# Second gelu moved from step 34 to step 55 of an attention and feed-forward pipeline

## The edit

The second gelu, with the making of its high half, moves from steps 34, 44 and 46 to steps 55, 57 and 59. Its input gets a buffer of its own (pre2), and the first gelu writes gated where it wrote acts. The third block of the first layer is computed in steps 54 and 55 (it took steps 52 to 59), the fourth in steps 56 to 59 (it took 60 to 63). Six matmuls whose result nobody reads are gone from step 34. The buffer of group values is doubled, two tiles no longer share o_chan, and the order of a few transfers changes.

```diff
-    + [("max3", 0, "act", 1), ("h1_0", -1, "act", 0), ("h1_1", -1, "act", 0), ("max0", 1, "act", 1),
-       ("h1_2", -1, "act", 0), ("h1_3", -1, "act", 0)]
+    + [("max3", 0, "act", 1), ("h1_0", -1, "act", 0), ("h1_1", -1, "act", 1), ("h1_2", -1, "act", 0),
+       ("max0", 1, "act", 0), ("h1_3", -1, "act", 1)]
-H1_STEPS = [(0, 44, 4), (1, 48, 4), (2, 52, 8), (3, 60, 4)]
+H1_STEPS = [(0, 44, 4), (1, 48, 4), (2, 54, 2), (3, 56, 4)]
...
+        pre2 = sb("pre2", [P, HC, N])
-        o_group = sb("o_group", [P, N])
+        o_group = sb("o_group", [P, 2, N])
-        y_post = o_chan[:, 0, :].rearrange("p (k c) -> p k c", c=C)
+        y_post = sb("y_post", [P, NT, C])
-        proj_out = o_chan[:, 1, :]
+        proj_out = sb("proj_out", [P, N])
...
# SyncE, transfers of one pass
                 move_max(b, 1)
-                move_max(b, 2)
                 if valid(b + 2) ...: # x_in of b + 2
+                if valid(b - 3):     # store of b - 3
+                move_o(b, 0)
+                move_max(b, 2)
                 if valid(b):         # x_res of b
-                if valid(b - 3):     # store of b - 3
                 move_kq(b + 1, 0)
-                move_o(b, 0)
                 move_o(b, 1)
...
# TensorE
-                if u == 34 and valid(b - 1):
-                    stay_busy(b, "up0", 6)
-                if u >= 44 and valid(b - 1):
+                if u >= 44 and any(c[1] <= u < c[1] + c[2] for c in H1_STEPS) and valid(b - 1):
...
# ScalarE
-            def gelu(last):
+            def gelu(last, dst, src):
                 act.wait_ge(emptied["act"], last)
                 for half in (slice(0, 2), slice(2, 4)):
-                    nc.scalar.activation(acts[:, half, :], pre[:, half, :], ACT.Gelu).then_inc(gelu_done, 1)
+                    nc.scalar.activation(dst[:, half, :], src[:, half, :], ACT.Gelu).then_inc(gelu_done, 1)
-                    gelu(fill_count(b - 1, "h1_3", "act"))
+                    gelu(fill_count(b - 1, "h1_3", "act"), gated, pre)
-                if u == 34 and valid(b - 2):
-                    gelu(fill_count(b, "h2_3", "act"))
-                if u in (34, 37, 39, 41) and valid(b - 1):
-                    o = (u - 34) // 2
+                if u in (35, 37, 39, 41) and valid(b - 1):
+                    o = (u - 35) // 2
...
-                if u in (44, 46) and valid(b - 2):
-                    half = (u - 44) // 2
+                if u == 55 and valid(b - 2):
+                    if valid(b - 3):
+                        wait(act, last_lo_done, 2 * (b - 2))
+                    gelu(fill_count(b, "h2_3", "act"), acts, pre2)
+                if u in (57, 59) and valid(b - 2):
+                    half = (u - 57) // 2
                     wait(act, gelu_done, 4 * (b - 2) + 3 + half)
                     nc.scalar.activation(hid_b[:, 0, 2 * half:2 * half + 2, :], acts[:, 2 * half:2 * half + 2, :],
                                          ACT.Identity).then_inc(last_hi_done, 1)
-                if u in (47, 51, 59, 63) and valid(b - 1):
-                    o = (47, 51, 59, 63).index(u)
+                if u in (47, 51, 56, 61) and valid(b - 1):
+                    o = (47, 51, 56, 61).index(u)
                     empty(b, f"h1_{o}", pre[:, o, :], scale=sh1[:, o:o + 1])
```

More of the change, by code:

```diff
@@ L186, in build @@
         max_moved = [sem(f"max_moved{g}") for g in range(G)]
-        o_moved = sem("o_moved")
+        o_moved = [sem(f"o_moved{half}") for half in (0, 1)]
         out_stored = sem("out_stored")
@@ L329, in move_o @@
                     return
-                wait_apart(sp, (o_emptied, 4 * j + g + 1), (o_scaled, j),
-                           *([(emptied["act"], fill_count(j, "x2T", "act"))] if valid(j - 1) else []))
+                wait_apart(sp, (o_emptied, 4 * j + g + 1), (oT_split, j))
                 for i in range(4):
                     h = 4 * g + i
-                    sp.dma_start(o_chan[D * h:D * h + D], o_group[32 * i:32 * i + 2 * D, :]).then_inc(o_moved, 16)
+                    sp.dma_start(o_chan[D * h:D * h + D], o_group[32 * i:32 * i + 2 * D, g % 2, :]).then_inc(o_moved[g % 2], 16)
             def body(b):
@@ L344, in body @@
                     sp.dma_start(x_in[:], xr[b + 2]).then_inc(x_in_loaded, 16)
+                if valid(b - 3):
+                    wait_apart(sp, (out_added, b - 2))
+                    sp.dma_start(outr[b - 3], y_out[:]).then_inc(out_stored, 16)
+                move_o(b, 0)
+                move_max(b, 2)
                 if valid(b):
@@ L347, in body @@
                     sp.dma_start(x_res[:], xr[b]).then_inc(x_res_loaded, 16)
-                if valid(b - 3):
-                    wait_apart(sp, (out_added, b - 2))
-                    sp.dma_start(outr[b - 3], y_out[:]).then_inc(out_stored, 16)
                 move_kq(b + 1, 0)
-                move_o(b, 0)
                 move_o(b, 1)
@@ L375, in turn_weights, with keep_busy @@
                 last.then_inc(wT_turned, 1)
-            def keep_busy(n):
+            def keep_busy(n, bank=0):
                 for _ in range(n):
-                    nc.tensor.matmul(fill_ps[:, 0, :], qkvp[:, 0, :P], qkvp[:, 0, :], start=True, stop=True)
+                    nc.tensor.matmul(fill_ps[:, bank, :], qkvp[:, 0, :P], qkvp[:, 0, :], start=True, stop=True)
             def stay_busy(b, name, n):
@@ L392, in early @@
                 if b == -1 and u >= 40 and u % 2:
-                    keep_busy(3)
+                    if u == 41:
+                        pe.wait_ge(emptied["dve"], fill_count(b, "v", "dve"))
+                    keep_busy(3, 1)
                 if b == 0 and u % 4 == 1:
                     pe.wait_ge(w_lo, min(u // WEIGHT_STEP, TURNED) + 1)
-                    keep_busy(4)
+                    if u == 57:
+                        pe.wait_ge(emptied["act"], fill_count(b, "max3", "act"))
+                    keep_busy(4, u // 57)
                 if b == 0 and u % WEIGHT_STEP == 2:
@@ L401, in early @@
                     else:
-                        keep_busy(2)
+                        keep_busy(2, u // 57)
                 if b == 1 and 4 <= u < 30 and u % 2:
@@ L584, in empty_o @@
                 act.wait_ge(pv_done, 16 * j + 4 * g + 4)
-                wait(act, o_moved, 64 * (4 * j + g))
-                nc.scalar.activation(o_group[:], o_ps[:], ACT.Identity).then_inc(o_emptied, 1)
-            def gelu(last):
+                wait(act, o_moved[g % 2], 64 * (2 * j + g // 2))
+                nc.scalar.activation(o_group[:, g % 2, :], o_ps[:], ACT.Identity).then_inc(o_emptied, 1)
+            def gelu(last, dst, src):
                 act.wait_ge(emptied["act"], last)
                 for half in (slice(0, 2), slice(2, 4)):
-                    nc.scalar.activation(acts[:, half, :], pre[:, half, :], ACT.Gelu).then_inc(gelu_done, 1)
+                    nc.scalar.activation(dst[:, half, :], src[:, half, :], ACT.Gelu).then_inc(gelu_done, 1)
             def empty_h2(b, o):
-                empty(b, f"h2_{o}", pre[:, o, :], scale=sh2[:, o:o + 1])
+                empty(b, f"h2_{o}", pre2[:, o, :], scale=sh2[:, o:o + 1])
             def empty_maxima(b, g):
@@ L609, in other @@
                 if u == 0 and valid(b - 2):
-                    if valid(b - 3):
-                        wait(act, last_lo_done, 2 * (b - 2))
-                    gelu(fill_count(b - 1, "h1_3", "act"))
+                    gelu(fill_count(b - 1, "h1_3", "act"), gated, pre)
                 if u == 3 and valid(b - 3):
@@ L621, in other @@
                 if u == 7 and valid(b - 2):
+                    if valid(b - 3):
+                        wait(act, gelu_done, 4 * (b - 2))
                     empty_h2(b, 0)
@@ L642, in other @@
                     empty(b, "x2T", turned[:])
-                if u == 34 and valid(b - 2):
-                    gelu(fill_count(b, "h2_3", "act"))
-                if u in (34, 37, 39, 41) and valid(b - 1):
-                    o = (u - 34) // 2
-                    if u == 34 and valid(b - 2):
-                        wait(act, gelu_done, 4 * (b - 1))
+                if u in (35, 37, 39, 41) and valid(b - 1):
+                    o = (u - 35) // 2
+                    if u == 35 and valid(b - 2):
+                        wait(act, gelu_done, 4 * (b - 2) + 2)
                     empty(b, f"gate{o}", pre[:, o, :], scale=s1[:, o:o + 1])
@@ L722, in other @@
                     wait_apart(dve, (gelu_done, 4 * (b - 2) + 1))
-                    split_hi(hid_a, acts, slice(0, 2))
+                    split_hi(hid_a, gated, slice(0, 2))
                 if u == 3 and valid(b - 2):
                     dve.wait_ge(hid_hi_done, 6 * (b - 2) + 5)
-                    split_lo(hid_a, acts, slice(0, 1))
+                    split_lo(hid_a, gated, slice(0, 1))
                     wait_apart(dve, (gelu_done, 4 * (b - 2) + 2))
-                    split_hi(hid_a, acts, slice(2, 4))
-                    split_lo(hid_a, acts, slice(1, 2))
```

(7 more changed lines are left out.)

## The computation

```python
# x: (16, 512, 128), 16 heads of 8 channels; hidden width 512
x = x + layernorm(attention(layernorm(x)))      # qkv, softmax(q k / sqrt(8)) v, proj
x = x + layernorm(ffn(layernorm(x)))
def ffn(x):                                     # every product has ternary weights and a scale per output
    h = silu(x @ w1 * s1) * (x @ w2 * s2)
    h = gelu(h @ h1 * sh1)                      # first hidden layer, gelu by erf
    h = gelu(h @ h2 * sh2)                      # second hidden layer
    return h @ w3 * s3
```

## Where the time went without the edit

| what | value |
|---|---|
| median of 3 runs | 1497.65 us (1497.51 to 1498.94) |
| profiled execution, its span | 1498.16 us, 1496.3 us |
| busy share of the span: TensorE, VectorE, ScalarE, GpSimd | 93%, 74%, 67%, 33% |
| one pass, 666.00 to 751.63 us of the span | 85.63 us, TensorE busy 82.88 |
| ACT gelu (L591), mean of one, and its table load | 1051 ns, 1283 ns |
| ACT table load back to exp (L675), and one exp | 1283 ns, 599 ns |
| ACT high half hid_b (L660) / GpSimd low half (L884), mean of one | 1062 / 2412 ns |
| GpSimd value columns (L894), inverse deviation (L875 + L877), mean of one | 316 ns (four in a group), 318 + 1046 ns |
| DVE row maxima of two tiles (L825) / ACT eviction to pre (L579), mean of one | 1216 / 688 ns |
| mean granted TensorE clock | 0.978 |

### Its profile

The page is one execution under the profiler, slowest core; times in us unless marked ns, Lnnn a source line. Parts: engine busy times, 40 slices in busy tenths (PEclk is TensorE's granted clock), DMA queues, the critical chain, the costliest instruction groups (busy, mean ns, idle before and its releaser), DMA issues. The chain is left out here.

```text
span 1496.3 us, 25443 instructions
## 1 busy us (share of the span) xinstructions
PE 1391.3 (93%) x7474; PEld 705.6 (47%) x7474; DVE 1103.9 (74%) x1903; ACT 999.7 (67%) x1670; POOL 498.1 (33%) x633
## 2 busy tenths in 40 slices
PE   7989999999999999999999999999999999999775
PEld 4444444544445454444445454444545444444453
DVE  4868778787968788687878878696878878684431
ACT  0555678677677777777677777767777767767331
POOL 2102224233433423333433423343342333332223
PEclk9999999999999999999999999999999999999988
DMA  5030312112120312112030211212031211200000
GB/s 133 13 58 15 57 18 48 26 40 37 34 37 14 60 18 48 30 36 38 13 57 15 57 22 41 34 33 36 14 60 18 50 28 30 40 19 12 11 0 15
DMA packets 54325, 51.17 MB, mean 34 GB/s; under 512 B 10232, under 2 KB 36216, under 8 KB 54264
## 3 DMA queue, kind: packets, MB, share of 16 engines
q1 hardware_dynamic: 54272, 50.50, 17.8%
HBM read 11.61 MB, written 4.19 MB: 11 GB/s over the span
## 5 line engine op out<-in xcount | busy, mean ns | idle before, releaser
L825 DVE TENSOR_REDUCE maxes<-s_ps 128x2 f32<-128x1024 f32 x506 | 615.3, 1216 | 250.6 <-PE s_ps L539 249.8
L675 ACT ACTIVATE probs<-sT_ps 128x512 f32<-128x512 f32 x1024 | 556.9, 599 | 299.5 <-PE sT_ps L520 297.6
L520 PE MATMUL sT_ps<-q_rows,k_rows 26*128 26x512 f32 x1024 | 278.0, 499 | 12.6 <-ACT probs L675 9.4
L552 PE MATMUL o_ps<-probs,v_cols 128*16 128x512 f32 x2048 | 274.3, 608 | 1.6 <-ACT o_group L586 1.6
L539 PE MATMUL s_ps<-k_rows,q_rows 24*128 24x512 f32 x1012 | 254.2, 498 | 17.5 <-DVE maxes L825 13.6
L520 PEld LDWEIGHTS sT_ps<-q_rows,k_rows 26*128 26x128 f32 x1024 | 103.7, 183 | 336.0 <-issue 192.8
L420 PE MATMUL fill_ps<-hid_a,h1T 128*128 128x512 f32 x768 | 228.4, 424 | 22.6 <-DVE hid_a L713 14.2
L420 PE MATMUL fill_ps<-hid_a,h2T 128*128 128x512 f32 x768 | 229.8, 418 | 4.9 <-ACT pre L579 4.7
L420 PEld LDWEIGHTS fill_ps<-hid_a,h1T 128*128 128x128 f32 x768 | 134.2, 192 | 86.2 <-issue 33.0
L420 PEld LDWEIGHTS fill_ps<-hid_a,h2T 128*128 128x128 f32 x768 | 132.6, 190 | 50.6 <-issue 21.5
L579 ACT ACTIVATE pre<-fill_ps,sh 128x512 f32<-128x512 f32 x128 | 88.0, 688 | 91.8 <-PE fill_ps L420 90.5
(11 more groups left out here) (102 smaller groups left out, 1645.1 us busy)
## 6 DMA issues: line engine op xcount, KB each, us to landing
q_rows<-q_split SPq DMA_DIRECT2D x256, 48.0 KB
k_rows<-k_split SPq DMA_DIRECT2D x256, 48.0 KB
o_chan<-o_group SPq DMA_DIRECT2D x256, 32.0 KB
x_in<-in_L_attn_x SPq DMA_DIRECT2D x16, 256.0 KB, 3.0
x_res<-in_L_attn_x SPq DMA_DIRECT2D x16, 256.0 KB, 3.3
out_x<-y_out SPq DMA_DIRECT2D x16, 256.0 KB, 3.2
q_rows<-max_rows SPq DMA_DIRECT2D x128, 8.0 KB
gated<-in_L_ffn_h_w SPq DMA_DIRECT2D x1, 1024.0 KB, 8.1
```

The lines of the kernel that those rows point to most:

```text
L520: nc.tensor.matmul(sT_ps[:, sT_bank(u), :], k_rows[strip, g, P * kt:P * kt + P], q_rows[strip, g, :], start=True, stop=True).then_inc(sT_d ...
L552: last = nc.tensor.matmul(o_ps[32 * i:32 * i + 2 * D, :], v_cols[:, kt, 4 * g + i, :], probs[:, t % 2, i, :], start=(kt == 0), stop=(kt == 3))
L675: nc.scalar.activation(probs[:, t % 2, i, :], sT_ps[:, sT_bank(u), :], ACT.Exp, scale=SCALE).then_inc(exp_done, 1)
L825: nc.vector.reduce_max(maxes[:, g % 2, qt, i:i + 2], banks, AX.X).then_inc(max_done, 1)
```

## Timing with the edit

Slower: a run takes 3.1% more time than it did.

The changed kernel takes 1543.18 us (median of 4 runs, 1542.42 to 1544.70) against 1497.58 us for the kernel before: the ratio is 1.0306, with a 95% interval of 1.0289 to 1.0324. That is 45.6 us slower. The forecast was 1535 us, range 1506 to 1552, slower; direction, size and range held, and the reasons held in part.

What follows compares the result with a forecast made beforehand. TensorE sets the pace, busy about 82.9 of 85.6 us a pass. A 4.6 us chain less 0.6 and 0.5, written as 3.3, costs 40 us over twelve passes, about 2 returned: 1535 us, range 1506 to 1552.

Steps and rivals of the forecast that it cites:

- the first term of the sum: Step 34: six unread matmuls buy nothing, but the gelu's leaving ends a 0.53 us ScalarE wait; gain about 0.6 us a pass.
- The empty steps: Steps 52, 53, 60 to 63 lose first-layer matmuls and run at VectorE's reduction plus scores; 1.2 to 2 us more.
- 4.6 less 0.6 less 0.5: Per pass: 4.6 us chain delay, less 0.6 regained at step 34, less 0.5 of a later ScalarE wait; written as 3.3.
- The chain: Steps 54 to 2: gelu delays ScalarE, GpSimd's inverse deviation and VectorE's normalisation; scores slip from 708.72 to about 713.3, 4.6 us.
- the partial passes: Passes other than the twelve full ones, forecast to give about 2 us back from the 40 us loss.

## Looking back

### Why the forecast held, and where its reasons did not

**Main cause.** The change makes TensorE, which sets the pace, stand still in new places of every pass, and behind such gaps the granted TensorE clock falls to its lower level (1.2 GHz). With unread matmuls laid into the gaps of the changed kernel, and every wait left in, the time went from 1543.2 to 1514.2 us: 29 of the 45.6 us. Against the kernel before, measured beside each, the excess fell from 45.6 to 35.2 and then 16.9 us. Twelve of the 29 us came with the six matmuls at step 34 alone (1531.4 us), the other 17 with nine more matmuls at steps 53, 61 and 1, after which the clock stayed up from 491 to 1437 us. The remaining 17 us over the kernel before (1514.2 against 1497.3, measured beside it) are the waits themselves: in a pass without falls (87.1 against 84.9 us) the steps around the packed first layer, 52 to 0, cost 1.9 us more and steps 0 to 4 1.4 more, and step 34 to step 52 cost 1.1 less because the gelu is gone from there.

**Removing the unread matmuls was forecast to be worth nothing; it was harmful.** The step that failed is the first term of the sum, a gain of about 0.6 us a pass at step 34. It was right that the gate product starts with the copy of v_tok whatever stands before it, and that the wait of 0.53 us for ScalarE goes. But it weighed the six matmuls by their 1.6 us alone and not by what they keep up. With them gone TensorE stood still for 1.56 us, and the clock fell behind it in all 13 full passes, for 3.4 us in ten and 6.8 in three. The stretch from step 34 to step 52 took 26.36 us against 25.93, 0.43 longer instead of 0.6 shorter; with the six matmuls put back it took 24.83. So moving the gelu was worth 1.1 us there, nearly twice what was forecast, and the fall cost 1.5. The kernel before without the six matmuls took 1499.9 us, 0.25% more: the same falls cost 0.4 us a pass where ScalarE's gelu holds TensorE up anyway. The price of a fall depends on what bounds the stretch behind it.

**The empty steps were sized rightly.** Forecast: 1.2 to 2 us more between step 52 and step 0, because those halves then run at the pace of VectorE and ScalarE. Measured: 15.67 us against 13.78, 1.89 more, and as much with the gaps filled and the clock up. The packing of the first layer alone, on the kernel before, cost 41 us (1538.4 us), its waits of 0.93 and 0.45 us together with 6.8 us a pass at the lower clock. The forecast counted these 1.2 to 2 us and then left them out of its sum, whose terms (4.6 less 0.6 less 0.5) make 3.5 us and not the 3.3 written.

**The chain was real but not the cause it was made.** The forecast let the second gelu, 4.6 us with its table loads, push the high halves, GpSimd's low halves and the inverse deviation of the next normalisation, until VectorE and then the scores of step 2 are 4.6 us late. As a timetable this was right: the inverse deviation was forecast for 43.7 us behind the copy of v_tok and came at 43.64, VectorE does wait 1.29 us for it, and the scores are 4.25 us later. But 0.43 us of that lateness come from step 34 to step 52 and 1.89 from the empty steps, and TensorE waits only 1.02 us for the maxima; all that steps 0 to 4 lost is 1.3 us, so no more than that is the part of the chain through GpSimd and VectorE. With the inverse deviation moved ahead of the low halves the time did not change beyond its scatter (1539.8 us, from 1532.7 to 1551.1), and with the matmuls back as well it was 1532.3 us against 1531.4 without that move; in the traces a pass got 0.3 us shorter. The normalisation then ran beside GpSimd's subtraction and took 2.20 us instead of 1.12, and TensorE still waited 0.72 us instead of 1.02. So this move swaps one cost of the late low halves for another, and how the 1.3 us between steps 0 and 4 divide between the chain and the empty steps is not shown. The Trainium skill, page "Trainium Architecture — The Big Picture", section "What this means for kernel authors", says that VectorE and GpSimd contend for one pair of ports as an exclusive lock; the trace with the inverse deviation moved agrees: the first of the four operations lasted up to 1.43 us instead of 0.34, until GpSimd's subtraction ended.

**The sum met the time in part by luck, because its errors were of opposite sign.** It had 3.3 us a pass from waits over twelve passes, 40 us, and 2 back from the partial passes. A pass became 4.3 us longer in the mean, 51 us over twelve passes, about half of it waits (2.05 us, by the passes with the gaps filled, 87.32 against 85.27) and half the clock (2.2 us). The partial passes at both ends gave back 6.7 us. The forecast had no term for the clock at all, and too much for waits.

**The halves of the change need each other and still lose.** The gelu at step 55 with the first layer's steps as before cost 40 us (1537.4 us): TensorE waited 2.35 us for the exponential of step 56. With the packing in front of it that wait is gone, but the packing empties six steps. Together, with the unread matmuls in place, they cost 35 us. At step 34 the gelu had cost TensorE a wait of 0.53 us and 1.1 us of the stretch up to step 52 in all.

On the clock the Trainium skill, page "TensorE: Matmul & The Clock Gate", section "A second HAM failure mode: psum-queue depth-cycling", describes a kernel in which frequent short idle times between groups of matmuls make the clock go back and forth between its two levels. The traces agree in kind: the gaps in front of the falls were 0.45 to 2.35 us long here, with TensorE busy for 90% of the span or more.

What stays open: which single gap sets off a fall. The kernel before has two waits of about 0.7 us in each pass and its clock falls behind one of them in four of 13 full passes, the kernel with the filled gaps has the same two and in nine passes its clock falls behind neither, and with the packing alone the clock falls behind waits of 0.93 and 0.45 us. No run varied one gap's length by itself. The two buffers of group values and the new order of transfers were not run alone either: the packing alone was without them, and the gelu alone had them.

### What to carry to other kernels

On an engine that is 96% busy, read each unread matmul as a support of the clock: before one is removed, look at what the next real instruction waits for, and if it starts no earlier the removal buys nothing and risks a fall. What the fall costs depends on the slack behind it: 0.4 us here with the gelu behind it, 1.5 without. When work is packed together to cover a long operation elsewhere, the steps it leaves empty run at the pace of the slower engines; price those steps, and look at the granted clock in windows of a few microseconds, since the 40 slices of a page hide it. A price found by removing one wait is only good if the released operation doesn't then run beside something that slows it.

### What the runs showed of the hardware

A gap of 1.55 to 1.65 us in TensorE's work was followed by 3.4 or 6.8 us at 1.2 GHz in 13 passes out of 13, and filling the gaps with unread matmuls ended the falls in the middle of the run: mean granted clock 0.957 with the gaps, 0.983 with them filled, 0.978 in the kernel before. With one gap filled the fall moved 27 us on, behind another gap. Four VectorE normalisations of 128 by 128 elements took 2.20 us beside a GpSimd subtraction of two SBUF operands and 1.12 us without it; the first of the four took all of the difference.
